# Staggering the four query blocks of an attention head by four steps and turning the negated maxima per block

### Which function is being tuned?

```python
q = ((x @ wq + bq) * HEAD_DIM ** (-0.5)).reshape(b, s, N_HEADS, HEAD_DIM)
k = (x @ wk + bk).reshape(b, s, N_HEADS, HEAD_DIM)
v = (x @ wv + bv).reshape(b, s, N_HEADS, HEAD_DIM)
scores = jnp.einsum('bqhd,bkhd->bhqk', q, k)
p = jax.nn.softmax(scores, axis=-1)
o = jnp.einsum('bhqk,bkhd->bqhd', p, v).reshape(b, s, d)
```

### What was edited?

The blocks of a head no longer take the same key tile in one step: block c runs 4c steps behind block 0, so that each block starts a head, and ends it, in a step of its own. The maxima run 8 steps ahead of block 0 in place of 20. A unit is now one block (four query tiles): negation, split, turn, ScalarE copy and row DMA are done per unit, 64 times in place of 16, and the output bank is copied out and stored block by block (60 copies of 32 partitions in place of 15 of 128). Ahead of the loop, 8 maxima steps run alone, then 12 steps with one to three score blocks and 2 full ones; behind it, 2 full steps and 12 with three to one blocks. The order of SyncE's loads and GpSimd's early work is changed to fit. The diff, cut to its core:

```diff
-AHEAD = NT + 4
+CHUNK = L // BANK
+UQ = NT // CHUNK
+STAGGER = NT // CHUNK
+AHEAD = 8
 LEAD = 2
-CHUNK = L // BANK
-N_STEP = NH * NT
+N_UNIT = NH * CHUNK
+FULL = STAGGER * (CHUNK - 1)
+N_STEP = NH * NT + FULL
...
+    begin = FULL + LEAD
+    end = begin + loops * body
...
+    def active(n):
+        return [c for c in range(CHUNK) if 0 <= n - STAGGER * c < NH * NT]
+
+    def scores_before(n):
+        return sum(len(active(m)) for m in range(n))
+
+    def turned_unit(n):
+        return (n + AHEAD - (UQ + 1)) // UQ if n % UQ == (UQ + 1 - AHEAD) % UQ else None
+
+    def started_unit(n):
+        return n // UQ if n % UQ == 0 and n // UQ < N_UNIT else None
+
+    def ended_group(n):
+        return [(m // NT, c) for c in range(CHUNK) for m in [n - STAGGER * c] if m % NT == NT - 1 and m >= 0]
...
+            def neg_rows(u, b, c):
+                sp.wait_ge(neg_T_ready, u + 1)
+                sp.dma_start(q_op[b][ROWS:ROWS + PARTS, BANK * c:BANK * (c + 1)].bitcast(F32), neg_T[:, :].bitcast(F32))\
+                  .then_inc(row_loaded, 16)
+
+            def store(h, b, c):
+                sp.wait_ge(o_taken, h * CHUNK + (CHUNK + c + 1))
+                sp.dma_start(scr["o"][bass.ds(h, 1), :, BANK * c:BANK * c + BANK].rearrange("o e q -> (o e) q"),
+                             o_out[b][32 * c:32 * c + HD + 1, :]).then_inc(o_stored[b], 16)
+
+            def unit(it, v):
+
+                h, c = v // CHUNK, v % CHUNK
+                neg_rows(it * units + v, h % G, c)
+                if (w := v - STORE_LAG) >= 0:
+                    store(it * G + w // CHUNK, w // CHUNK % G, w % CHUNK)
+                if h >= 2 and c < 3:
+                    if c == 0:
+                        sp.wait_ge(score_ready, it * (units * NT) + (scores_before((h - 1) * NT + FULL)))
...
-            neg_rows(0, 0)
+            for u in range(2 * CHUNK):
+                unit(0, u)
...
+            split_neg(0)
             for i in range(NT):
                 link(pool.tensor_scalar(x1[:, i, :], z[:, i, :], norm_y.shift[:, i:i + 1], None, ALU.add))
+            split_neg(1)
             for i in range(NT):
                 link(pool.tensor_scalar(z[:, i, :], z[:, i, :], norm_12.scale[:, 0, i:i + 1],
                                         norm_12.shift[:, 0, i:i + 1], ALU.mult, ALU.add))
             pool.nop().then_inc(z_ready, 1)
-
-            def split_neg(h):
-
-                pool.wait_ge(neg_max, h + 1)
-                part = [neg_parts[:, NT * i:NT * (i + 1)] for i in range(PARTS)]
-                pool.tensor_tensor(part[0], neg[:, :], zeros[:, :], ALU.add).then_inc(neg_chain, 1)
-                pool.wait_ge(neg_chain, h + 1)
-                pool.tensor_tensor(part[1], neg[:, :], part[0].bitcast(F32), ALU.subtract).then_inc(neg_ready, 1)
-
-            split_neg(0)
+            split_neg(2)
             for e in range(2):
                 pool.wait_ge(w_hi_ready, e + 1)
                 ew.pool_lo(pool, e)
+                split_neg(3 + e)
...
+            def take_out(it, n):
+                for h, c in ended_group(n):
+                    at = slice(32 * c, 32 * c + 32)
+                    act.wait_ge(pv_done, it * body + (FREE_PROB + n + 1))
+                    act.wait_ge(o_stored[h % G], it * (16 * CHUNK) + (h // G + 1) * (16 * CHUNK))
+                    act.activation(o_out[h % G][at, :], ps_o[at, :], ACT.Copy).then_inc(o_taken, 1)
...
+            take_neg(0, 0, 0)
             for e in range(2):
                 act.wait_ge(w_loaded[e], 32)
                 ew.scalar_hi(act, e).then_inc(w_hi_ready, 1)
-            act.nop().then_inc(exp_done, FREE_SCORE)
-            act.nop().then_inc(o_taken, 1)
-            for b in range(G):
-                act.nop().then_inc(o_stored[b], 16 * CHUNK)
-            take_neg(0, 0, 0, first=True)
-            for s in range(LEAD):
-                exps(s, s)
+            for n in range(FULL):
+                exps(0, n)
+                if (u := turned_unit(n)) is not None:
+                    take_neg(0, u, scores_before(n + 1))
+            def full_step(it, n):
+                exps(it, n, range(0, BEFORE_OUT))
+                if (u := turned_unit(n)) is not None:
+                    take_neg(it, u, scores_before(n) + TURN_AT)
+                if n >= begin:
+                    take_out(it, n - LEAD)
+                exps(it, n, range(BEFORE_OUT, CHUNK))
+
+            for n in range(FULL, begin):
+                full_step(0, n)
             with act.Fori(0, loops) as it:
                 for q in range(body):
-                    n = q + LEAD
-                    exps(it * body + n, n, range(0, BEFORE_OUT))
-                    if n % NT == TURN:
-                        take_neg(it * G + (n // NT + 1), n)
-                    if q % NT == NT - 1:
-                        take_out(it * G + q // NT, it, q // NT)
-                    exps(it * body + n, n, range(BEFORE_OUT, CHUNK))
-            for s in range(loops * body + LEAD, N_STEP):
-                exps(s, s)
-            act.wait_ge(pv_done, FREE_PROB + NH * NT)
+                    full_step(it, begin + q)
...
+            def negate(it, u):
+
+                first = isinstance(it, int) and u == 0
+                dve.wait_ge(max_done, it * (body * 2) + (FREE_MAX + (u + 1) * UQ * 2))
                 if not first:
-                    dve.wait_ge(neg_turned, h)
-                dve.tensor_reduce(neg[:, :], maxes[:, :, :], AX.X, ALU.max, negate=True).then_inc(neg_max, 1)
...
+            for t in range(AHEAD):
+                maxima(0, t)
+                if (u := turned_unit(t - AHEAD)) is not None and u >= 0:
+                    turn_neg(0, u, 0)
+            turned(0, 0)
+            for n in range(FULL):
                 for c in range(CHUNK):
-                    max_score(t, t, 0, c)
-                if t == NT + 1:
-                    turn_neg(0, 0, 0, 0)
-            pe.wait_ge(neg_T_ready, 1)
-            pe.wait_ge(row_loaded, 16)
-            for s in range(LEAD):
-                for c in range(CHUNK):
-                    score(s, s, c)
+                    if c in active(n):
+                        score(0, n, active(n).index(c), c)
+                    maxima(0, n + AHEAD, [c])
+                    if n >= LEAD and c == BEFORE_OUT - 1:
+                        outputs(0, n - LEAD)
+                if (u := turned_unit(n)) is not None:
+                    turn_neg(0, u, scores_before(n + 1))
+                    turned(0, u)
+
+            def full_step(it, n):
+                for c in range(BEFORE_OUT):
+                    score(it, n, c, c)
+                    maxima(it, n + AHEAD, [c])
+                outputs(it, n - LEAD)
+                u = turned_unit(n)
+                if u is not None:
+                    turn_neg(it, u, scores_before(n) + TURN_AT)
+                for c in range(BEFORE_OUT, CHUNK):
+                    if u is not None and c == TURN_AT:
+                        turned(it, u)
+                    score(it, n, c, c)
+                    maxima(it, n + AHEAD, [c])
+
+            for n in range(FULL, begin):
+                full_step(0, n)
             with pe.Fori(0, loops) as it:
                 for q in range(body):
-                    n = q + LEAD
-                    s = it * body + n
-                    if n % NT == 0:
-                        pe.wait_ge(row_loaded, it * (16 * G) + (n // NT + 1) * 16)
-
-                    m = n + AHEAD
-                    t = it * body + m
-                    for c in range(BEFORE_OUT):
-                        score(s, n, c)
-                        max_score(t, m, it, c)
-                    outputs(it * body + q, q, it * G + q // NT)
-                    turned = n % NT == TURN
-                    if turned:
-                        turn_neg(it * G + (n // NT + 1), s, n)
-                    for c in range(BEFORE_OUT, CHUNK):
-                        if turned and c == TURN_AT:
-                            pe.wait_ge(neg_T_ready, it * G + (n // NT + 2))
-                        score(s, n, c)
-                        max_score(t, m, it, c)
-            for s in range(loops * body + LEAD, N_STEP):
-                for c in range(BEFORE_OUT):
-                    score(s, s, c)
-                outputs(s - LEAD, s - LEAD, NH - 1)
-                for c in range(BEFORE_OUT, CHUNK):
-                    score(s, s, c)
-            for s in range(N_STEP - LEAD, N_STEP):
-                outputs(s, s, NH - 1)
+                    full_step(it, begin + q)
...
```

More of the change, by code:

```diff
@@ L986, in attention @@
         maxes = sb("maxes", [P, NT, 2])
[L987 to L989 removed]
+        neg = sb("neg", [P, UQ])
+        zeros = sb("zeros", [P, UQ])
+        neg_T = sb("neg_T", [PARTS * UQ, P], F32R)
         z_ready = sem("z_ready")
@@ L1018, in attention, with score_bank @@
         N_LOAD = 6
-        TURN = 13
+        BEFORE_OUT = 2
         TURN_AT = CHUNK - 1
-        BEFORE_OUT = 2
         FREE_SCORE, FREE_MAX, FREE_PROB = 3, 2, 3
```

(177 more changed lines are left out.)

1 line of the change is left out of this document (added).

### What did one profiled run look like?

One profiled execution on the slowest core, in us unless ns is written; L12 is line 12 of the kernel. 1 busy time (PEld: TensorE's weight loads), 2 busy tenths in 40 slices (PEclk: granted clock), 3 DMA queues, 4 the chain that ended last, 5 costly groups with the idle time before them and its releaser, 6 DMA issues. The chain is left out here.

```text
span 1261.2 us, 20304 instructions
## 1 busy us (share of the span) xinstructions
PE 1105.5 (88%) x6198; PEld 595.1 (47%) x6198; DVE 980.9 (78%) x1194; ACT 814.6 (65%) x1506; POOL 127.5 (10%) x178
## 2 busy tenths in 40 slices
PE   5799992379999989998999899989999968999994
PEld 2588882234333333333333333333333346777773
DVE  5866669278888878887889788878898557677677
ACT  4652521102788768876878678867888746788874
POOL 1400006611000000000000000000000007121110
PEclk9989995755999999998999899999999978999998
DMA  6140300530011011001001101110100201321001
GB/s 140 69 121 19 69 2 9 177 90 7 1 38 32 8 38 36 17 23 39 25 15 37 39 2 36 37 30 10 37 4 2 65 8 34 120 89 61 33 34 34
DMA packets 23922, 53.14 MB, mean 42 GB/s; under 512 B 5268, under 2 KB 16212, under 8 KB 19824
## 3 DMA queue, kind: packets, MB, share of 16 engines
q1 hardware_dynamic: 20557, 50.57, 13.1%
q10 hardware_dynamic: 3228, 1.18, 0.6%
q0 software_dynamic: 32, 0.00, 0.0%
HBM read 40.74 MB, written 6.41 MB: 37 GB/s over the span
## 5 line engine op out<-in xcount | busy, mean ns | idle before, releaser
L1180 DVE TENSOR_REDUCE at_maxes<-ps_m 128x1 f32<-128x1024 f32 x524 | 617.6, 1220 | 125.7 <-PE ps_m L1230 122.4
L1135 ACT ACTIVATE at_prob<-ps_s 128x512 f32<-128x512 f32 x1024 | 529.7, 602 | 158.1 <-PE ps_s L1217 135.1
L1230 PE MATMUL ps_m<-so_k,so_q 64*128 64x512 f32 x1048 | 433.1, 491 | 31.8 <-DMA so_q<-scr_q 25.1
L1217 PE MATMUL ps_s<-so_q,so_k 64*128 64x512 f32 x1024 | 381.9, 452 | 36.1 <-issue 12.4
L1217 PEld LDWEIGHTS ps_s<-so_q,so_k 64*128 64x128 f32 x1024 | 172.6, 187 | 333.0 <-ACT at_prob L1135 297.4
L1250 PE MATMUL ps_o<-at_prob,so_v 128*32 128x512 f32 x2048 | 283.7, 612 | 0.2
L1230 PEld LDWEIGHTS ps_m<-so_k,so_q 64*128 64x128 f32 x1048 | 182.9, 197 | 84.2 <-DVE at_maxes L1180 45.2
L1622 ACT ACTIVATE ex_hid<-ps_h,ex_b_e 128x512 f32<-128x512 f32 x128 | 90.6, 708 | 32.3 <-PE ps_h L1800 29.8
L1623 ACT ACTIVATE ex_hid_hi<-ps_h,ex_b_e 128x512 fp32r<-128x512 f32 x128 | 91.3, 713 | 0.0
L1584 DVE TENSOR_TENSOR ex_hid_lo<-ex_hid,ex_hid_hi 128x512 fp32r<-128x512 f32 x112 | 84.3, 793 | 0.0
L1250 PEld LDWEIGHTS ps_o<-at_prob,so_v 128*32 128x32 f32 x2048 | 41.2, 108 | 74.1 <-ACT at_prob L1135 50.7
(11 more groups left out here) (265 smaller groups left out, 1065.3 us busy)
## 6 DMA issues: line engine op xcount, KB each, us to landing
so_k<-scr_k SPq DMA_DIRECT2D x32, 256.0 KB
so_q<-scr_q SPq DMA_DIRECT2D x64, 128.0 KB
ex_gate_b<-scr_gate SPq DMA_DIRECT2D x8, 1024.0 KB, 4.8
ew_w<-in_L_ffn_w_dram SPq DMA_DIRECT2D x16, 256.0 KB, 3.5
hy_m_fwd<-in_c_fwd_dram SPq DMA_DIRECT2D x1, 2112.0 KB, 7.8
hy_m_inv_i<-in_c_inv_dram SPq DMA_DIRECT2D x1, 2112.0 KB, 8.5
hy_spec_re<-hy_spec_re SPq DMA_DIRECT2D x2, 1056.0 KB, 7.1
hy_spec_im<-hy_spec_im SPq DMA_DIRECT2D x2, 1056.0 KB, 11.8
```

The costliest lines, as they stand in the source:

```text
L1135: act.activation(prob[n % 3][:, BANK * c:BANK * (c + 1)], score_bank(n, c), ACT.Exp)\
L1180: dve.tensor_reduce(maxes[:, n % NT, half:half + 1], ps_m[:, half, :], AX.X, ALU.max)\
L1217: pe.matmul(score_bank(n, c), k_op[b][0:TILE_ROWS, P * k:P * (k + 1)], q_op[b][0:TILE_ROWS, BANK * c:BANK * (c + 1)], start=True, stop=True)\
L1230: ins = pe.matmul(ps_m[:, c // 2, BANK * (c % 2):BANK * (c % 2 + 1)], q_op[b][rows, P * i:P * (i + 1)], k_op[b][rows, BANK * c:BANK * (c + ...
```

### How fast was the old version?

| what | before |
|---|---|
| median of 3 runs | 1261.72 us (1261.55 to 1262.57) |
| profiled execution, its time / its span | 1263.06 us / 1261.2 us |
| TensorE, VectorE, ScalarE, GpSimd busy | 88%, 78%, 65%, 10% |
| max reduction (L1180) | 524 of 1220 ns mean |
| exponential (L1135) | 1024, first at 312.6 us, last at 1014.6 us |
| first / last start of a score matmul (L1217) | 311.4 / 1013.9 us |
| negation (L1188) | 16 of 186 ns median |
| mean granted TensorE clock | 0.926 |

### What was expected?

The prediction took the ring of score matmul, exponential, next score matmul and outputs, closed by three score banks, as the bound. 1261.7 + 52 (shared steps) + 10 (start) - 7 (end) = 1317 us, called 1314 for slack, range 1288 to 1336.

### Faster or slower?

The edit cost 5.9% of the run time.

The changed kernel took 1333.36 us (median of 4 runs, 1332.08 to 1345.12) against 1261.63 us for the kernel before (median of 4 runs), 71.7 us more; the ratio is 1.059, 95% interval 1.053 to 1.065. The forecast was 1314 us, range 1288 to 1336. The profiled execution took 1333.44 us, its span 1331.3 us, 70.1 us more than that of before.

What follows compares the result with a forecast made beforehand.

Steps and rivals of the forecast that it cites:

- What bounds a step: Plain loop step: ring of score matmul, exponential, next score matmul and outputs, closed by three score banks; 2.60 us, 0.53 us ScalarE wait.
- The shared step: Every fourth loop step: turn and output copy in a row before the third exponential lose 0.98 us, 60 times; +52 us.
- The start: Before the loop: first unit's row DMA stands behind weight loads in SyncE's order, 10 us bubble no longer hidden; +10 us.
- The end: After the loop: 32 exponentials follow in place of 56, but normalization limits the gain; at most -9 us, taken as -7.
- The sum of 52 + 10 - 7: Whole kernel: shared steps, start and end added to 1261.7 us give 1317 us, called 1314 since some may meet slack.

### Why was the prediction right in its direction and short in its size?

**Main cause.** The change made the kernel 71.7 us slower mainly for two reasons. With the next head's operand loads in two portions, queries first, in place of three, 38 us of it went (1296.57 us; 33.5 us above before in place of 71.7): the loads had come too late for the matmuls that read them. With the turn of the negated maxima moved one step away from the output copy as well, another 21 us went (1275.23 us, 12.2 us above): the two ScalarE copies had stood in line in one step. These two are shown by runs; they make up 59 of the 72 us. What is left is mostly the larger number of copies: a head without other disturbance still took 43.75 us against 42.31, 22 us in 15 heads, partly won back at the ends of the loop passes and of the stage.

**What bounds a step: right.** The prediction took a plain step as a ring of score matmul, exponential, next score matmul and outputs, 2.60 us, with 0.53 us of ScalarE's time to spare. Steps without a turn took 2.61 us after the change too, with 0.54 us of gap.

**The shared step: right in mechanism, too large in size.** The prediction said that row copy (0.27 us) and output copy (0.60 us) would stand in line ahead of the third exponential in every fourth step and cost 0.98 us each time, +52 us net. Three of four such steps cost about 0.9 us and one about 0.6; a head without other disturbance took 45.03 us against 42.31, +41 us in 15 heads. The step of its sum that was mis-sized: it took the full copy for every block, and 0.48 us per head for before, where 42.31 - 16 x 2.605 = 0.63 was lost. When the two copies were put in different steps, four steps took 10.98 us in place of 11.33, and the total fell by 21 us. So about half of the 41 us came from their sharing a step and the other half from their number.

**The loads: missed.** The prediction had no term for the operand loads, which the change spread over three blocks' times, the four query loads last. In the head whose first maxima matmul started at 598.30 us they were issued between 5.0 and 1.6 us before the maxima matmul that reads them was due, and 13 heads waited for them, up to 2.3 us each (24.9 us of direct wait). Behind ten of these waits the granted clock went from 1.00 to 0.50 for a few microseconds, and the 13 stretches of four steps that held a wait lost 37.6 us: the three without a fall of the clock lost what they waited (5.3 us for 5.4), the ten with it 32.4 us for 19.5. This is the failed step: the sum counted what the change does on ScalarE and TensorE, and passed over when SyncE now issues the transfers. Issuing all six loads at once, eight steps sooner for the queries, was only half a cure (1314.45 us), for then the next block's row, 4 KB, stood behind them in the queue; with the turn one step later as well, and so one step less for the row to land, that wait grew from 13.3 to 60.1 us and the time to 1361.78 us.

Windows of 2 us of the traces show how the loads move: while the query loads run, the DMA engines' share is about 0.50 and 120 to 156 GB/s, while the key loads run 0.12 to 0.17 and 50 to 60 GB/s. The page "DMA: Bandwidth & Descriptors" of the Trainium skill, section "Rules for kernel authors", says that a transfer whose outermost dimension is a leading broadcast of c copies runs on at most c of the 16 engines. The key load leads with a broadcast of 2 and the query load with one of 8; by that rule the shares would be at most 2/16 = 0.125 and 8/16 = 0.50, an estimate from that page, and the windows come close to it. The same page, section "Queues, rings and completion order", says that each DMA engine takes descriptors in ring order; the 4 KB row that landed 8 us after its issue, when the key loads ahead of it were done, agrees with it. No run here changed the shape of a load.

**The start: right in size, its cause only in part.** The prediction said that the first row would stand behind the weight loads in SyncE's order and open a bubble of 10 us, +10 us in all. VectorE stood idle for 12.15 us, and the loop was 8.4 us later. With the row issued ahead of the weight loads, in the kernel with the loads in two portions and the turn one step later, the idle time was still 8.26 us, and the total fell by 2.9 us, which the spread of the runs does not clear.

**The end: right.** The prediction said -7 us, at most -9, since the normalization would take over from the last exponentials as what ends the stage. It ended at 1086.5 us, after the last output copy (1085.1), and the end was 9.7 us shorter.

**Loop ends: not in the prediction.** Before and after, each end of a loop pass costs time (6.2 to 7.0 us before, 4.0 to 5.5 after); the change won 7 us there. Why is open.

The sum of 52 + 10 - 7 = 55 us, rounded down to 52 in the 1314 us, should have been 41 + 38 - 7 + 8 - 10 = 70. The load term, 38 us, was missing whole; that the measured time still lies in the forecast's range is in part luck, since the copies came out 11 us cheaper than forecast, the loop ends 7 us and the end 3 us.

### What carries over to other kernels?

When a change splits work into finer units, redo the timetable of the transfers as well as that of the engines: ask for each load when it is issued, how long it moves, what stands behind it in the queue, and which step reads it. A small transfer that the next step needs should not follow a large slow one on one queue; 4 KB cost up to 5.7 us here. And put two small jobs of an engine into two different gaps: in one step the row copy and the output copy cost 0.9 us together, in two steps about 0.25 us each.

### What did the runs show of the hardware?

Two back-to-back instructions of ScalarE followed each other more closely when both began at partition 0. The output copy of block 0 (partitions 0 to 31) began 0.18 us after the row copy, the others 0.29 us after; the four exponentials behind began 0.67 and 0.91 us after the row copy's start. ScalarE's timeline after the change, block 0 first:

```profile
483.49 0.27 ACT L1181 ACTIVATE at_neg_T<-ps_s 8x128 fp32r<-8x128 f32 x1 [0.54 <-PE ps_s L1291]
483.67 0.59 ACT L1188 ACTIVATE at_o_out<-ps_o 32x512 f32<-32x512 f32 x1
484.16 2.01 ACT L1174 ACTIVATE at_prob<-ps_s 128x512 f32<-128x512 f32 x4
...
494.56 0.27 ACT L1181 ACTIVATE at_neg_T<-ps_s 8x128 fp32r<-8x128 f32 x1 [0.53 <-PE ps_s L1291]
494.85 0.59 ACT L1188 ACTIVATE at_o_out<-ps_o 32x512 f32<-32x512 f32 x1
495.47 2.06 ACT L1174 ACTIVATE at_prob<-ps_s 128x512 f32<-128x512 f32 x4
```

With the two copies in different steps the pattern was the same: the exponentials behind the output copy began 0.49 us after it for block 0 (427.06 and 427.55 us) and 0.61 us after it for the block shown at 583.49 us. That the partition is what matters is read from such rows alone; no run varied it. And a late load cost more than its wait where the granted clock fell to 0.50 behind it: ten waits of 1.52 to 2.26 us cost 32.4 us in place of 19.5. The length of the wait did not tell which: the clock stayed at 1.00 behind one of 2.07 us.
